# Causal masks of the attention probabilities: from DVE to Pool for 14 of 16 heads

## The edit

For pairs 0 to 6 (14 heads, 224 steps) the mask is multiplied by Pool, with the same operands, and signalled on a new semaphore `m_pool`; the last pair keeps its masks on DVE. Pool's loads of `wv_s` and `wkq_s` are put into the same loop, at fixed steps between the masks: the load of pair p+1's `wkq_s` at the first step of pair p. The load of `wo_s` follows the loop.

```diff
-            e.wait_ge(sem["fl_pe"], AT["V", 0, 31] + 1)
-            e.dma_start(wv[:, :], wv_d[1, :, :]).then_inc(sem["d_wv"], 16)
-            for p in range(2, NP):
-                e.wait_ge(sem["fl_pe"], AT["Q", p - 2, 3] + 1)
-                wkq_load(p)
+            def mask(g):
+
+                odd = (noff(g) // 64) % 2
+                w = 64 * (1 + odd)
+                seg = bass.AP(ptb, (g % 3) * 1024 + noff(g) - 64 * odd, [[3 * 1024, 128], [512, 2], [1, w]])
+                e.wait_ge(sem["e_act"], g + 1)
+                e.tensor_tensor(seg, seg, bass.AP(dmask, 128 - w, [[128, 128], [0, 2], [1, w]]),
+                                ALU.mult).then_inc(sem["m_pool"], 1)
+
+            e.wait_ge(sem["d_c"], 64)
+            e.wait_ge(sem["one_pool"], 4)
+            for g in range((NP - 1) * 80):
+                p, qb, kb = STEPS[g]
+                if (p, qb, kb) == (0, 3, 0):
+                    e.wait_ge(sem["fl_pe"], AT["V", 0, 31] + 1)
+                    e.dma_start(wv[:, :], wv_d[1, :, :]).then_inc(sem["d_wv"], 16)
+                if p > 0 and qb == 0 and kb == 0:
+
+                    e.wait_ge(sem["fl_pe"], AT["Q", p - 1, 3] + 1)
+                    wkq_load(p + 1)
+                if is_diag(g):
+                    mask(g)
 
             e.wait_ge(sem["fl_pe"], AT["Q", 7, 3] + 1)
             e.dma_start(bass.AP(wo, 0, [[NP * E, 128], [E, NP], [1, E]]),
@@ -508,8 +525,10 @@
 
             def values(g):
                 p, qb, kb = STEPS[g]
-                if is_diag(g):
-                    e.wait_ge(sem["m_dve"], sum(is_diag(x) for x in range(g + 1)))
+                if is_diag(g) and p < NP - 1:
+                    e.wait_ge(sem["m_pool"], sum(is_diag(x) for x in range(g + 1)))
+                elif is_diag(g):
+                    e.wait_ge(sem["m_dve"], sum(is_diag(x) for x in range((NP - 1) * 80, g + 1)))
                 else:
                     e.wait_ge(sem["e_act"], g + 1)
@@ -797,7 +816,7 @@
             for g in range(NSTEP):
                 p, qb, kb = STEPS[g]
-                if is_diag(g):
+                if is_diag(g) and p == NP - 1:
```

More of the change, by code:

```diff
@@ L279, in build_program @@
         "d_w1 d_w2 d_ob d_xr0 d_xr1 d_xr2 d_b1 d_b2 d_l1 d_l2 d_out0 d_out1 d_out2 "
-        "one_pool s_pe e_act m_dve av_pe nm_dve fl_pe fe_dve bg_dve dself xb_pool ve_dve rs_pool x1_dve "
+        "one_pool s_pe e_act m_dve m_pool av_pe nm_dve fl_pe fe_dve bg_dve dself xb_pool ve_dve rs_pool x1_dve "
         "q1_dve t_pe te_act f1_pe b1_dve g_act sq_act q2_dve f2_pe fo_dve ob_dve x2_pool pself").split()
```

## The computation

```python
# x: (4, 4096, 1024), 16 heads of 64
q, k, v = split(einsum('bse,ehd->bshd', x, qkv_w) + qkv_b)
logits = einsum('bqhd,bkhd->bhqk', q, k) / sqrt(64)
probs  = softmax(where(tril, logits, -large))          # causal
attn   = einsum('bhqk,bkhd->bqhd', probs, v)
x = layernorm(x + einsum('bqhd,hde->bqe', attn, out_w) + out_b)
# then a feed-forward part 1024 -> 4096 -> 1024 with ternary weights and
# 8-bit activations, GELU and a layernorm between, and a last layernorm
x = layernorm(x + ffn(x))
```

## Where the time went without the edit

| | |
|---|---|
| time, median of 3 runs | 1524.76 us (1524.56 to 1526.6) |
| the profiled execution | 1523.99 us, span of its slowest core 1522.4 us |
| spans of the 8 cores | 1509.4 to 1522.4 us |
| busy PE, DVE, ACT, POOL | 1287.0 (85%), 960.0 (63%), 786.3 (52%), 127.2 us (8%) |
| chain that ended last, by engine | PE 53%, DVE 16%, ACT 11%, issue 9%, DMA 7%, POOL 2% |

### Its profile

The page is one execution under the profiler, slowest core; times in us unless marked ns, Lnnn a source line. Parts: engine busy times, 40 slices in busy tenths (PEclk is TensorE's granted clock), DMA queues, the critical chain, the costliest instruction groups (busy, mean ns, idle before and its releaser), DMA issues.

```text
span 1522.4 us, 30327 instructions; the slowest of 8 cores (1509.4 to 1522.4 us)
## 1 busy us (share of the span) xinstructions
PE 1287.0 (85%) x9988; PEld 639.3 (42%) x9988; DVE 960.0 (63%) x1653; ACT 786.3 (52%) x1058; POOL 127.2 (8%) x127
## 2 busy tenths in 40 slices
PE   4899999899999998989478847599888889889896
PEld 1444444444444444545233423244444444344443
DVE  1332266567565566757234545788888888888874
ACT  0245667677587777969435603344443444444441
POOL 3000000000000000000123320000000101010100
PEclk9999999999999999999588978799999999999998
DMA  9912046557244353524841260000000000000000
GB/s 142 160 34 43 15 126 213 154 189 236 69 127 118 120 153 95 184 59 158 225 143 56 71 152 14 1 14 15 15 15 15 14 15 15 29 14 15 14 15 28
DMA packets 45936, 125.27 MB, mean 82 GB/s; under 512 B 4704, under 2 KB 21088, under 8 KB 44128
## 3 DMA queue, kind: packets, MB, share of 16 engines
q1 hardware_dynamic: 34272, 101.84, 20.7%
q0 software_dynamic: 11376, 19.40, 8.4%
q10 hardware_dynamic: 144, 2.10, 0.5%
HBM read 125.94 MB, written 16.78 MB: 94 GB/s over the span
## 4 chain that ended last, share of the span: by engine, by line
PE 53%; DVE 16%; ACT 11%; issue 9%; DMA 7%; POOL 2%; DVEq 1%; ACTq 0%; POOLq 0%; SPq 0%
PE psA L600 14%; ACT ptb L640 9%; PE pf L452 8%; PE pf L462 8%; PE psS L504 7%; PE psS L583 6%; PE psA L523 6%; DVE hp L863 4%; DMA wo_s<-wo 3%; DMA xr<-xq 2%; DVE q L910 2%; PE pf L487 2%; PE pf L565 1%; DMA wv_s<-wv 1%; DVE ptb L806 1%
## 5 line engine op out<-in xcount | busy, mean ns | idle before, releaser
L640 ACT ACTIVATE ptb<-psS 128x1024 bf16<-128x1024 f32 (+7 forms) x640 | 547.4, 875 | 287.3 <-PE psS L504 271.4
L523 PEld LDWEIGHTS psA<-vv,ptb 128*128 128x128 bf16 x4352 | 216.1, 99 | 201.6 <-issue 100.8
L600 PE MATMUL psA<-w2s,q2T 128*128 128x512 fp8e4 x1024 | 257.5, 397 | 44.1 <-ACT q2T L652 44.1
L523 PE MATMUL psA<-vv,ptb 128*128 128x65 bf16 x4352 | 244.7, 196 | 51.4 <-DVE ptb L806 44.7
L452 PE MATMUL pf<-xT,wkq_s 128*128 128x512 bf16 x768 | 240.6, 394 | 25.4 <-DMA xT<-xt 18.1
L583 PE MATMUL psS<-w1s,q1T 128*128 128x512 fp8e4 x1024 | 232.2, 386 | 15.7 <-ACT q1T L652 15.7
L504 PE MATMUL psS<-qT,kT 64*128 64x512 bf16 (+7 forms) x1280 | 231.7, 357 | 15.7 <-ACT ptb L640 12.0
L667 ACT ACTIVATE gt<-hp 128x1024 bf16<-128x1024 f32 x64 | 67.6, 1057 | 187.1 <-DVE hp L863 187.1
L600 PEld LDWEIGHTS psA<-w2s,q2T 128*128 128x128 bf16 x1024 | 97.9, 101 | 152.3 <-issue 68.2
L583 PEld LDWEIGHTS psS<-w1s,q1T 128*128 128x128 bf16 x1024 | 99.9, 99 | 136.4 <-issue 26.4
L462 PE MATMUL pf<-wv_s,xT 128*128 128x512 bf16 x512 | 141.7, 396 | 6.4 <-DVE vv L746 3.6
(11 more groups left out here) (83 smaller groups left out, 975.1 us busy)
## 6 DMA issues: line engine op xcount, KB each, us to landing
stage<-w1t SPq DMA_DIRECT2D x64, 512.0 KB, 4.8
stage<-w2t SPq DMA_DIRECT2D x64, 512.0 KB, 4.7
xT<-xt POOLq DMA_DIRECT2D x8, 1024.0 KB, 41.0
wspill<-tern SPq DMA_DIRECT2D x64, 128.0 KB, 2.0
xr<-xq SPq DMA_DIRECT2D x16, 512.0 KB, 3.8
out<-xr SPq DMA_DIRECT2D x16, 512.0 KB, 2.6
wkq_s<-wkq POOLq DMA_DIRECT2D x8, 512.0 KB, 5.7
w1s<-wspill SPq DMA_DIRECT2D x4, 1024.0 KB, 16.0
```

Of the source, the lines that this page charges most:

```text
L523: i = e.matmul(psA[:, h * 512 + c * 65:h * 512 + (c + 1) * 65], ptb[:, po:po + 128], vv[:, vo + 65 * h:vo + 65 * (h + 1)], start=(kb == 0 ...
L600: r = e.matmul(psA[:, nn * 512:(nn + 1) * 512], q2T[:, cc * 128:(cc + 1) * 128], w2s[:, cc * E + nn * 512:cc * E + (nn + 1) * 512], start= ...
L640: e.activation(bass.AP(ptb, (g % 3) * 1024 + noff(g), [[3 * 1024, 128], [512, 2], [1, w]]), bass.AP(psS[g % 2], noff(g), [[1024, 128], [51 ...
```

## Timing with the edit

Change in run time: -1.1%.

| | before | after |
|---|---|---|
| time, median of 4 runs | 1525.28 us | 1508.63 us (1506.28 to 1511.17) |
| ratio of the times | | 0.9891, 95% interval 0.9878 to 0.9903 |
| spans of the 8 cores | 1509.4 to 1522.4 us | 1496.8 to 1509.4 us |
| from the start to the last exp of pair 0 (mean of the cores, as in the rows below) | 181.5 us | 182.5 us |
| pairs 1 to 4 | 381.1 us | 355.1 us |

The kernel is 1.1% faster: -16.7 us where -7 us was forecast. A pair is counted from the last exp of the pair before to its own last exp. The gain, 26 us, lies wholly in pairs 1 to 4; pairs 5 to 7 give 8.9 us back, and the stretches before and after them 2.8 more.

What follows compares the result with a forecast made beforehand. The prediction took TensorE to set the pace in attention, held up first by masks in DVE's line. Its terms, -32 + 11 + 10 + 4 = -7 us, gave 1518 us, range 1496 to 1545.

Steps and rivals of the forecast that it cites:

- 32 us of mask waits: Attention: masks moved off DVE's line give back most of TensorE's 34.4 us of waits; 32 us counted, savings on evacuations included.
- 11 us for longer masks: Short steps of a query block: Pool's masks last up to 0.3 us longer; 0.4 us for each of 28 blocks.
- 14 us for later loads: Pool's loads standing between masks make TensorE wait: 10 us for the pair weights, 4 us for wo.
- late loads of `wkq_s`: Pairs 5 and 6: weights asked for after the previous pair's last mask stall TensorE about 5 us twice, 10 us.
- later load of `wo_s`: After pair 6's last mask: the load, already costing a 20.9 us wait, comes seven short steps later, 4 us.
- a weight tile first: DVE's line in attention: masks mostly wait behind a weight tile, 1285 ns for its last step alone, or an evacuation.
- The rival, Pool and DVE slowing each other at SBUF: Nearly all 224 masks take 0.8 us or more, TensorE waits 0.25 us each: +36 us, 1561 us; slower given 0.30.

## Review

### Why the prediction was too small

**Direction and mechanism were right.** TensorE sets the pace in attention, and it waited for masks that stood in line on DVE. Moving 224 masks to Pool took 26 us out of pairs 1 to 4 of the eight pairs of heads (mean of the cores) and made the kernel 16.7 us faster (1525.28 to 1508.63 us), although each mask takes twice as long on Pool (483 and 667 ns for 236 and 286).

**The step that failed: the sum priced mask waits as waiting alone.** It took 32 us of mask waits as gained, added 11 us for longer masks and 14 us for later loads, and came to -7 us; faster matmuls stood in it at nothing, although the window that it started from showed a granted clock of 0.97. On core 1 in pairs 1 to 4 the kernel before was busy 351.24 of 383.30 us on TensorE and idle 32.1; after, busy 340.14 of 354.90 and idle 14.8, for the same matmuls. So 17.3 us of the gain were waiting, and 11.1 us were matmuls that ran at the full clock of 2.4 GHz (granted 1.00) in place of stretches at 1.2 GHz (0.50). 25 of 26 falls of the clock there before, on all cores, came in or just behind a mask wait of 1.0 us or more; after, no mask wait was that long, and one fall was left. That this is cause and not company was shown by holding back one mask in each of 16 blocks: waits rose by 15.5 us, the clock lost (time at the low clock times the share not granted) rose from 0.2 to 9.4 us, and on core 5 the same matmuls took 6.8 us longer. All 30 falls there came at the end of a pair; the 48 waits of 1.0 us or more in a pair's second and third blocks had no fall behind them, and why is not shown. The Trainium skill (TensorE: Matmul & The Clock Gate, Part 1: The HAM clock gate) says that this clock has two levels and is gated by how busy the engine has been. The trace agrees as to the levels: granted 1.00 and 0.50, with one matmul form at 0.39 us and 0.61.

**The terms of waiting nearly held.** Mean of the cores, in us (`wkq_s` are the weights of the K and Q projection, `wo_s` those of the output projection):

| term | forecast | measured |
|---|---|---|
| waits for DVE's masks, pairs 1 to 6 | -32 | -28.0 |
| waits for Pool's masks | +11 | +6.8 |
| late loads of `wkq_s` | +10 | +8.2 |
| later load of `wo_s` | +4 | +3.2 |
| sum | -7 | -9.8 |
| clock in pairs 1 to 4 | not counted | -8.3 |
| TensorE's busy time in pairs 5 and 6 | not counted | +1.0 |
| the stretches ahead of pair 1 and behind pair 7 | not counted | +2.8 |

The first term was a little too large, Pool's too large by 4 us. The main rest is the clock. (Its row is the clock lost, added up over the records; the busy time of TensorE in these pairs fell by 9.5 us, and by 11.1 on core 1.) The sum and the three rows below it come to -14.3 us, and the mean span fell by 14.2.

**What the masks stood behind.** The prediction named a weight tile first. Before, in pairs 1 to 6, 17.1 us of mask waits per core had only evacuations (copies of a finished PSUM bank) ahead of the first mask of DVE's line, 5.1 us only weight tiles, and 5.5 us both. A wait behind evacuations was the shorter one, 0.55 us on average against 0.85 behind weight tiles, but there were five times as many (247 and 48 on all cores). An evacuation can itself have to wait for TensorE to finish the bank, 1.51 us in one case on core 1, and a mask whose data are ready waits with it.

**What gave it nothing: the time DVE was freed of.** With DVE made to wait for the same exps and do 78 us of useless reductions in the places of the masks, the kernel took 1509.21 us, as without them. So the gain is the masks' place in line and not DVE's load.

**The loads were priced rightly and are the change's own loss.** With the loads of `wkq_s` put a pair ahead again and the masks left on Pool, the kernel took 1499.33 us, 9.3 less. Here the clock added little. TensorE was at the low clock for 17.1 us of pairs 5 and 6, but busy in only 9.3 of them; and with the loads early the fall at the end of pair 5 stayed on every core. On core 1 the busy time fell by 1.8 us only.

**The rival, Pool and DVE slowing each other at SBUF, does occur, but rarely.** A mask of 128 columns took 1234 ns on average in place of 425 where DVE's weight comparison ran beside it, 8 times on each core. The rival priced it for all 224.

What stays open: whether the order of DVE's own program, with masks ahead of evacuations, would have given the same without Pool; it was not tried.

### What to carry to other kernels

A short operation that the critical engine waits for can be better placed on an engine whose line is empty, even if it takes twice as long there, as the masks did here; count the time to its end, not its duration. When waits of TensorE are added up, look at the granted clock behind them too: here 17 us less waiting for masks in pairs 1 to 4 came with 9.5 us less busy time for the same matmuls (mean of the cores). When work moves into an in-order program, ask what that program's other items, loads above all, now wait for: here the late loads cost 9.8 us in pairs 5 and 6.

### What the runs showed of the hardware

Pool's mask of 128 columns was slowed threefold by one DVE instruction, and by no other that ran beside it. Pool's and DVE's timelines after, where a block of masks begins:

```profile
564.68 2.31 POOL L372 TENSOR_TENSOR ptb<-ptb,dmaskb 128x128 bf16<-128x128 bf16 x3 [11.19 <-ACT ptb L659]
```

```profile
563.57 0.74 DVE L806 TENSOR_SCALAR gb<-stage,st 128x1024 bf16<-128x1024 f32 x1
564.41 1.28 DVE L808 SCALAR_TENSOR_TENSOR tern<-stage,st,gb 128x1024 fp8e4<-128x1024 f32 x1
```

In each of 64 cases on the eight cores in which a mask ran beside the comparison that reads `stage` and `gb`, the mask took 722 to 1409 ns; beside evacuations from PSUM, beside reductions of `stage` and alone it took 414 to 432. The comparison itself stayed at 1284 ns. No mask of 256 columns ran beside it. The Trainium skill (SBUF — State Buffer, Who interferes with whom) says that a DVE instruction with two SBUF inputs contends with a GpSimd instruction that reads SBUF, and that one with at most one such input, outside certain modes, does not. The trace agrees on both: 1234 ns beside the one with two inputs, 426 beside the reduction with one.
